# A new order of all five engines in a pipelined transformer block: one bank for y, one last residual per batch, output projection behind the score pair

**Profiler page.** One profiled execution on the slowest core, in us unless ns is written; L12 is line 12 of the kernel. 1 busy time (PEld: TensorE's weight loads), 2 busy tenths in 40 slices (PEclk: granted clock), 3 DMA queues, 4 the chain that ended last, 5 costly groups with the idle time before them and its releaser, 6 DMA issues.

```text
span 478.1 us, 7279 instructions
## 1 busy us (share of the span) xinstructions
PE 436.8 (91%) x2449; PEld 263.9 (55%) x2449; DVE 390.3 (82%) x1137; ACT 305.5 (64%) x694; POOL 310.7 (65%) x381
## 2 busy tenths in 40 slices
PE   3887999999999999999999999999999999986555
PEld 2453545656566574756565655647575656453424
DVE  3565379797998989897979899898989798987674
ACT  1374757686767868686867677686768676653322
POOL 5613466868768586877686785858776867464622
PEclk9898899999999999999999999999999999999797
DMA  4000000000101010101001010101010000000000
GB/s 111 22 1 23 0 24 0 25 21 1 45 2 45 0 45 1 45 1 43 3 1 45 0 47 0 45 0 46 0 46 1 15 10 0 23 1 22 1 22 22
DMA packets 18886, 9.65 MB, mean 20 GB/s; under 512 B 1121, under 2 KB 18850, under 8 KB 18850
## 3 DMA queue, kind: packets, MB, share of 16 engines
q1 hardware_dynamic: 18850, 9.20, 6.8%
HBM read 5.00 MB, written 4.19 MB: 19 GB/s over the span
## 4 chain that ended last, share of the span: by engine, by line
PE 73%; ACT 13%; DVE 8%; POOL 4%; issue 1%; SPq 1%; DMA 0%; ACTq 0%
PE ps_b L863 12%; PE ps_score L851 11%; PE ps_probsT L857 10%; PE ps_gate L880 6%; PE ps_up L894 5%; ACT probsT L387 5%; PE ps_up L884 4%; PE ps_gate L870 3%; ACT probs L382 3%; PE ps_b L894 3%; PE ps_up L843 3%; PE ps_gate L836 3%; PE ps_gate L894 3%; PE ps_up L889 2%; DVE neg_max L568 2%; DVE hid L619 2%
## 5 line engine op out<-in xcount | busy, mean ns | idle before, releaser
L382 ACT ACTIVATE probs<-ps_score,neg_max 128x512 f32<-128x512 f32 x128 | 87.6, 687 | 33.6 <-DVE neg_max L568 31.8
L568 DVE TENSOR_REDUCE neg_max<-ps_score 128x1 f32<-128x512 f32 x128 | 85.8, 684 | 24.7 <-PE ps_score L851 22.9
L857 PEld LDWEIGHTS ps_probsT<-ident,probs 128*128 128x128 f32 x512 | 58.6, 143 | 55.7 <-ACT probsT L387 23.1
L857 PE MATMUL ps_probsT<-ident,probs 128*128 128x128 f32 x512 | 79.6, 284 | 6.8 <-ACT probs L382 4.2
L293 POOL TENSOR_TENSOR hid_v<-hid_v,hid_shrunk 128x352 f32<-128x352 f32 x64 | 53.8, 851 | 41.5 <-DVE hid_v L637 41.5
L851 PE MATMUL ps_score<-kT,qT 64*128 64x512 f32 x256 | 74.5, 659 | 1.5 <-ACT probs L382 1.3
L387 ACT ACTIVATE probsT<-ps_probsT 128x512 f32<-128x512 f32 x128 | 72.9, 599 | 1.2 <-PE ps_probsT L857 1.0
L289 POOL TENSOR_TENSOR hid_v<-hid,hid_inv 128x352 f32<-128x352 f32 x64 | 53.5, 847 | 19.8 <-DVE hid_inv L630 19.8
L863 PE MATMUL ps_b<-probsT,v 128*64 128x512 f32 x256 | 58.5, 598 | 1.3 <-ACT probsT L387 0.7
L880 PE MATMUL ps_gate<-gateT,uT 128*128 128x352 f32 x128 | 50.6, 476 | 5.2 <-DVE gated L615 4.4
L401 ACT ACTIVATE tanh_g<-ps_gate 128x352 f32<-128x352 f32 x64 | 29.6, 462 | 38.1 <-PE ps_gate L880 38.1
(11 more groups left out here) (105 smaller groups left out, 838.3 us busy)
## 6 DMA issues: line engine op xcount, KB each, us to landing
x_in<-in_x SPq DMA_DIRECT2D x16, 256.0 KB, 3.1
out_x<-y SPq DMA_DIRECT2D x16, 256.0 KB, 2.4
fw<-in_w_down SPq DMA_DIRECT2D x1, 176.0 KB, 2.4
fw<-in_w_gate SPq DMA_DIRECT2D x2, 64.0 KB, 2.2
fw<-in_w_up SPq DMA_DIRECT2D x2, 64.0 KB, 2.1
w_raw<-in_wq_w SPq DMA_DIRECT2D x1, 64.0 KB
w_raw<-in_wk_w SPq DMA_DIRECT2D x1, 64.0 KB
w_raw<-in_wv_w SPq DMA_DIRECT2D x1, 64.0 KB
```

The costliest lines, as they stand in the source:

```text
L382: act.activation(probs[s][:, :], ps_score[s % H][:, :], ACT.Exp, bias=neg_max[:, s:s + 1], accum_out=row_sum[b % 2][:, s:s + 1]).then_inc( ...
L568: dve.tensor_reduce(neg_max[:, s:s + 1], ps_score[s % H][:, :], AX.X, ALU.max, negate=True).then_inc(max_done[s], 1)
L857: ins = pe.transpose(ps_pT[s][:, k * P:(k + 1) * P], probs[s][:, k * P:(k + 1) * P], ident[:, :])
```

**Old kernel.**

| what | value |
|---|---|
| median of three executions (lowest to highest) | 479.18 us (477.26 to 479.96) |
| profiled execution: time, span of the core | 480.01 us, 478.1 us |
| TensorE (PE) busy | 436.8 us, 91% of the span |
| VectorE (DVE) busy | 390.3 us, 82% |
| GpSimd (POOL), ScalarE (ACT) busy | 310.7 us (65%), 305.5 us (64%) |
| PE share of the chain that ended last | 73% |
| mean granted TensorE clock | 0.975 of full speed |

**Task.**

```python
x = x + attention(layernorm(x))          # q,k,v,o: 128x128 with biases, 2 heads, softmax over 512 keys
u = fp4(layernorm(x))                    # blocks of 16: scale = max|.|/6, round to {0,.5,1,1.5,2,3,4,6}
h = silu(u @ fp4(w_gate).T) * (u @ fp4(w_up).T)      # 512 x 352 a batch
x = x + fp4(h) @ fp4(w_down).T
```

**Modification.** The order of work of every engine within a step is written anew, and the steps are cut at another place (20 steps on the compute engines, before 20 or 21). The four shared banks are given out anew: the attention result, the gate product and the whole y of a batch (four tiles of 128 columns) share `ps_gate`; three of four transposed hidden tiles share `ps_b`. The last residual is one addition of 128x512 for each batch, before it was four of 128x128. The output projection follows directly on score pair 0 of the next batch, and the two hidden transposes that stood there come ahead of the scores. Row maxima 2 and 3, the second set of statistics, and the scores, transposes and exponentials of the first query tiles move from the head of one step to the end of the step before. Loads are issued one step later in the index, with the same wait. The cut diff has the banks, the residual, the end of VectorE's step and the second half of TensorE's step; the first half of the step holds the same calls in another order, and ScalarE and GpSimd are reordered in the same way.

```diff
@@ -140,10 +140,14 @@
         ps_gate = bank("ps_gate")
         ps_up = bank("ps_up")
 
-        ps_xT, ps_q, ps_k, ps_v = ps_a, ps_gate, ps_a, ps_up
-        ps_pT = (ps_probsT[1], ps_probsT[0], ps_probsT[1], ps_probsT[1], ps_probsT[0], ps_probsT[1], ps_probsT[0], ps_probsT[1])
-        ps_attn, ps_proj, ps_uT = ps_b, (ps_gate, ps_a), ps_b
-        ps_hT = (ps_up, ps_b, ps_gate, ps_up)
+        ps_s = (ps_score, ps_score, ps_score, ps_score)
+        ps_xT, ps_q, ps_k, ps_v = ps_a, ps_b, ps_a, ps_a
+        ps_pT = (ps_probsT[0], ps_probsT[0], ps_probsT[1], ps_probsT[1], ps_probsT[0], ps_probsT[1], ps_probsT[0], ps_probsT[1])
+        ps_attn, ps_proj, ps_uT = ps_gate, (ps_up, ps_a), ps_up
+        ps_g = (ps_gate, ps_gate, ps_gate, ps_gate)
+        ps_u = (ps_up, ps_up, ps_up, ps_up)
+        ps_hT = (ps_up, ps_b, ps_b, ps_b)
+        ps_y = ps_gate
 
...
 
-            def residual_out(b, t):
-                dve.tensor_tensor(y[b % 2][:, t, :], ps_hT[t][:, NC * P:NC * P + D], x_mid[b % 3][:, t, :],
-                                  ALU.add).then_inc(y_done[t], 1)
+            def residual_out(b):
+                dve.tensor_tensor(flat(y[b % 2][:, :, :]), ps_y[:, :], flat(x_mid[b % 3][:, :, :]), ALU.add).then_inc(y_done, 1)
 
...
                     u_unround(n - 3)
-                if has(4):
-                    wait(dve, hid_grid_done[2], 2 * (n - 4) + 1)
-                    unround_hidden(n - 4, 2)
-                if n == 1:
-                    round_ffn_weights(1)
                 if has(1):
                     wait(dve, score_psum[0], n)
-                    row_max(n - 1, 0)
+                    row_max(n - 1, 1)
                 if has(2):
                     wait(dve, proj_psum, n - 1)
                     if n == 2:
                         wait(dve, inv_sum_done, n - 1)
                     add_head0(n - 2)
                 if has(4):
-                    wait(dve, down_psum[1], n - 3)
+                    wait(dve, down_psum[3], n - 3)
                     if n in (17, 18, 19):
                         wait(dve, y_stored[(n - 6) % 2], stores(n - 6))
-                    residual_out(n - 4, 1)
-                    wait(dve, down_psum[0], n - 3)
-                    residual_out(n - 4, 0)
-                if has(1):
-                    wait(dve, score_psum[0], n)
-                    row_max(n - 1, 1)
-                if has(4):
-                    wait(dve, down_psum[2], n - 3)
-                    residual_out(n - 4, 2)
+                    residual_out(n - 4)
                 if n == 1:
                     round_ffn_weights(2)
-                if has(4):
-                    wait(dve, down_psum[3], n - 3)
-                    residual_out(n - 4, 3)
+                if n == 0:
+                    ffn_weight_scales()
                 if has(2):
                     wait(dve, half_done, n - 1)
                     add_head1(n - 2)
-                if has(3):
-                    wait(dve, tanh_done[0], n - 2)
-                    gate_times_tanh(n - 3, 0)
-
-            steps(step, oldest=4)
+                if has(1):
+                    wait(dve, score_psum[1], n)
+                    row_max(n - 1, 2)
+                    wait(dve, score_psum[1], n)
+                    row_max(n - 1, 3)
+                if has(2):
+                    wait(dve, x_mid_done, n - 1)
+                    stats_mid(n - 2)
+                if n == 0:
+                    round_ffn_weights(0)
+                if has(2):
+                    wait(dve, stats2_done, n - 1)
+                    moments_mid(n - 2)
+
+            steps(step, 0, 20)
 
...
@@ -891,7 +872,7 @@
 
             def down_product(b, t):
                 for c, (r0, rows) in enumerate(CHUNKS):
-                    ins = pe.matmul(ps_hT[t][:, NC * P:NC * P + D], hidT[t][0:rows, c, :], downT[0:rows, c, :],
+                    ins = pe.matmul(ps_y[:, t * P:(t + 1) * P], hidT[t][0:rows, c, :], downT[0:rows, c, :],
                                     start=(c == 0), stop=(c == NC - 1))
                 ins.then_inc(down_psum[t], 1)
 
@@ -907,122 +888,121 @@
...
-                if has(2):
-                    wait(pe, probsT_done[3], n - 1)
-                    transpose_probs(n - 2, 5)
-                if has(1):
+                if n == 2:
+                    transpose_ffn_weights()
+                if has(2):
+                    wait(pe, probsT_done[7], n - 1)
                     wait(pe, gated_done[3], n - 3)
+                    attend_values(n - 2)
+                if has(4):
+                    wait(pe, hid_fp4_done[0], n - 3)
+                    wait(pe, hid_done[3], n - 3)
+                    transpose_hidden(n - 4, 0)
+                    wait(pe, hid_fp4_done[1], n - 3)
+                    if n - 1 < B:
+                        wait(pe, q_done, n)
+                    transpose_hidden(n - 4, 1)
+                if has(1):
+                    wait(pe, k_done, n)
                     if n in (1, 2, 3):
-                        wait(pe, x_normT_done, n)
-                    project_q(n - 1)
-                if has(2):
-                    wait(pe, probs_done[6], n - 1)
-                    transpose_probs(n - 2, 6)
-                    wait(pe, probsT_done[5], n - 1)
-                    transpose_probs(n - 2, 7)
-                if has(1):
-                    wait(pe, hid_done[3], n - 3)
-                    if n in (1, 2, 3):
+                        wait(pe, q_done, n)
+                    scores(n - 1, 0)
+                if has(2):
+                    wait(pe, hidT_done[0], n - 3)
+                    if n in (2, 3):
+                        wait(pe, attn_done, n - 1)
+                    project_out(n - 2)
+                if has(4):
+                    wait(pe, hidT_done[0], n - 3)
+                    down_product(n - 4, 0)
+                    wait(pe, hid_fp4_done[2], n - 3)
+                    wait(pe, hidT_done[1], n - 3)
+                    transpose_hidden(n - 4, 2)
+                if has(1):
+                    wait(pe, probs_done[0], n)
+                    transpose_probs(n - 1, 0)
+                if has(4):
+                    wait(pe, hidT_done[1], n - 3)
+                    down_product(n - 4, 1)
+                    wait(pe, hid_fp4_done[3], n - 3)
+                    wait(pe, hidT_done[2], n - 3)
+                    transpose_hidden(n - 4, 3)
+                    wait(pe, hidT_done[2], n - 3)
+                    down_product(n - 4, 2)
+                if has(3):
+                    wait(pe, u_fp4_done, n - 2)
+                    if n - 2 < B:
+                        wait(pe, half_done, n - 1)
+                    transpose_u(n - 3)
+                if has(4):
+                    wait(pe, hidT_done[3], n - 3)
+                    down_product(n - 4, 3)
+                if has(1):
+                    wait(pe, probs_done[1], n)
+                    scores(n - 1, 1)
+                    wait(pe, probsT_done[0], n)
+                    transpose_probs(n - 1, 1)
+                if has(3):
+                    wait(pe, uT_done, n - 2)
+                    wait(pe, y_done, n - 3)
+                    gate_product(n - 3, 0)
+                if has(1):
+                    wait(pe, x_mid_done, n - 1)
+                    if n == 1:
                         wait(pe, x_normT_done, n)
                     project_v(n - 1)
-                if n == 2:
-                    transpose_ffn_weights()
-                if has(2):
-                    wait(pe, probsT_done[7], n - 1)
-                    attend_values(n - 2)
-                if has(1):
-                    wait(pe, q_done, n)
-                    scores(n - 1, 0)
-                if has(4):
-                    wait(pe, hid_fp4_done[1], n - 3)
-                    if n - 2 < B:
-                        wait(pe, attn_done, n - 1)
-                    transpose_hidden(n - 4, 1)
-                    wait(pe, hid_fp4_done[0], n - 3)
-                    transpose_hidden(n - 4, 0)
-                if has(2):
-                    wait(pe, attn_done, n - 1)
-                    project_out(n - 2)
-                if has(4):
-                    wait(pe, hidT_done[1], n - 3)
-                    down_product(n - 4, 1)
-
-            steps(step, oldest=5)
+                if has(3):
+                    wait(pe, uT_done, n - 2)
+                    up_product(n - 3, 0)
+
+            steps(step, 0, 20)
```

More of the change, by code:

```diff
@@ L207, in head_rows, with steps @@
             return slice(h * DH, (h + 1) * DH)
-        def steps(step, oldest):
-            for n in range(B + oldest):
+        def steps(step, first, end):
+            for n in range(first, end):
                 step(n, lambda age: 0 <= n - age < B)
@@ L237, in step @@
             def step(n, has):
+                if has(2) and n - 2 >= 2:
+                    wait(sp, x_bias_done, n - 3)
+                    load(n - 2)
                 if has(6):
-                    wait(sp, y_done[3], n - 5)
```

(223 more changed lines are left out.)

247 lines of the change are left out of this document (34 added, 213 removed).

**After the run.** Slower: a run takes 0.8% more time than it did.

| | before | after |
|---|---|---|
| median of nine executions (lowest to highest) | 477.26 us (476.52 to 479.96) | 481.98 us (481.13 to 482.43) |
| ratio over all executions (the two medians alone give 1.010) | | 1.008, 95% interval 1.0063 to 1.0097 |
| profiled execution: time, span | 480.01, 478.1 us | 481.91, 480.0 us |
| one period in the steady part | 26.12 us | 26.76 us |
| PE share of the chain that ended last | 73% | 43% |

(The profiled execution before was the slowest of its nine, so the two spans differ by less than the medians; the period is the cleaner measure.)

A forecast was written before the change was run, and what follows sets the result against it. It took TensorE to bound the kernel; 479.2 us less 5.4 for adjoining 64-row groups, with about 0.7 given back to small waits, made 474.5 us, between 466 and 486 (chances 0.55 faster, 0.16 same, 0.29 slower).

The forecast's parts named there:

- TensorE bounds, so only TensorE's own time counts, unless the new order makes it wait.: Steady part: TensorE, busy 290.97 of 292.00 us, sets the 26.12 us period; no matmul is removed, only their order changes.
- the allowance of 0.7 us: Whole kernel: about 0.7 us of the saving given back to small waits.
- A projection directly behind the scores saves 0.15 + 0.19 = 0.34 us a batch, 5.4 us in all.: TensorE: adjoining 64-row groups make a hidden transpose 0.15 us and the projection's first matmul 0.19 us cheaper, over 16 batches.
- The wide residual takes some 0.6 us a batch off VectorE, off the path.: VectorE: one gathered residual of perhaps 0.7 us replaces four operations of about 345 ns, without shortening the path.
- The strongest way to the other side: Gate product waits for the residual, v projection for four additions: TensorE loses 0.8 us a period, 487 us; slower 0.29.
- Start and drain unchanged, give or take 3 us.: Start and drain of the kernel, where latencies rule: taken as unchanged, within 3 us either way.

**Why the prediction was wrong.**

**The main cause of the slower time is a loop of waits through GpSimd's queue.** The new order on GpSimd puts the wait for the second moments of a batch (the statistics of x_mid) at the head of its step, ahead of the normalisation of the next x. GpSimd idles 4.73 us a period there, and then works in order: normalise u, normalise x (1.3 us for the deviation and 3.2 us), scale the hidden tiles. ScalarE rounds hidden tile 1 ahead of the copy that the attention products need, so TensorE waits, by way of ScalarE, for GpSimd: 15.6 us in 13 batches. The attention products lead to the output projection, the down products, the residual, x_mid and the next moments, and the loop closes at 26.76 us a period against 26.12 before. With the normalisation of x moved behind the rest of GpSimd's step, into the idle time, the kernel took 470.98 us. There the bias addition, which frees the buffer for the next load, came behind it and the load came late; with the bias addition ahead of it again, as the changed kernel has it, the kernel took 465.98 us and 25.34 us a period, all of it TensorE. So some 16 of the changed kernel's 481.98 us hang on where GpSimd normalises x.

Point by point:

- *"TensorE bounds, so only TensorE's own time counts, unless the new order makes it wait."* This is the step that failed, with the allowance of 0.7 us that the sum gave for such waits; the trace has 15.6 us. That TensorE was busy 290.97 of 292.00 us before showed that next to nothing held it in the old order. It says nothing of the new one, in which every engine's queue was rewritten. The sum has no term for GpSimd's order, where the work that used to fill a wait (1.19 us idle before) went behind that wait. Reading what each wait is followed by would have shown it. That 481.98 us lies between the 466 and 486 that were stated is luck: neither end was worked out from this loop.
- *A projection directly behind the scores saves 0.15 + 0.19 = 0.34 us a batch, 5.4 us in all.* Mis-sized: against the kernel before, 0.20 us came. The first piece of the projection fell from 0.30 to 0.10 us. The first hidden transpose was moved from behind the scores to behind the attention products, and costs 0.48 us there as well, so its 0.15 was not saved; 16 batches make about 3.2 us. Even this can show only once TensorE bounds. With x normalised in the idle time, putting one hidden transpose back between the scores and the projection cost 5.0 us (465.98 to 470.94 us), and its period, 25.70 us, is 0.36 us longer than the 25.34 without it: the 0.20, and 0.15 for that transpose, while the other one keeps its 0.48. The Trainium skill, "TensorEngine Tiling (Array Packing)", section Key Properties, says that a change of tiling mode drains TensorE. These 0.15 and 0.20 us, on an engine with no idle time, fit that; that a drain is what they are, no run shows. In the changed kernel as it stands the saving is only handed to the loop.
- *The wide residual takes some 0.6 us a batch off VectorE, off the path.* It took off less, and it stands on the path. Four additions of 0.28 to 0.29 us became one of 0.69 us, about 0.5 us less. But VectorE waits 1.88 us for the last down product, adds, and only then makes x_mid, maxima and statistics, 4.1 us in the loop. With x_mid made ahead of the residual, and nothing else changed, the kernel took 473.93 us, 8 us less. Nor did VectorE's busy time fall: 262.27/292 of 26.12 us is 23.5 us a period before, and 265.32/292 of 26.76 us is 24.3 us after, since one un-rounding operation a period takes 2.1 us, where the others take about 0.5.
- *The strongest way to the other side.* The prediction named the wait of the next gate product for the one residual and of the v projection for x_mid, at 487 us. The direction came, by another road: in the trace after, the residual ends at 251.26 us and the gate product begins at 252.01 directly behind a transpose; x_mid ends at 252.30 and the v projection begins at 252.61 directly behind the gate product. Neither held TensorE in the steady part (the gate product waited for the residual twice in the drain, 1.8 us in all). What the same operations delayed was the statistics for GpSimd.
- *Start and drain unchanged, give or take 3 us.* In the profiled executions the attention of batch 2 (counted from 0) came 3.4 us earlier (79.19 against 82.60 us), twelve periods lost 6.2 us, and from the attention of batch 14 to the end 0.9 us came back. The start is not a clean comparison: from 40 to 64 us the profile before had a granted clock of 0.86, the one after 1.00.

ScalarE's order alone was not the cause: with the copy put ahead of the rounding the wait before the attention products went, TensorE stopped 0.59 us for GpSimd at a hidden transpose just behind them, and the kernel took 478.87 us. The wait had only moved to a later operation of the same GpSimd queue, in part by way of a VectorE operation of 2.1 us.

What stays open: 25.34 us a period is 0.78 below the kernel before. The projection explains 0.20 of it (0.89 us from its first piece to the down products, where it was 1.09), and the four down products 0.17 (2.87 us, where they took 3.04). The rest, about 0.4 us, lies in other changes of order on TensorE and in a wait for ScalarE that the old order had, and was not taken apart. Nor was it tested what the new banks cost or save by themselves; with the normalisation moved they stay in place, and TensorE has no idle time.

**What to carry to other kernels.**

When an order is rewritten on all engines, the engine that bounded the old trace need not bound the new one: follow one full round of dependencies through every queue, and look at what stands behind each wait that comes late. Work that nothing needs soon belongs in front of or into such a wait, not behind it; but when it moves, look at what it releases too, here the buffer of the next load. If a fix only shifts the wait to the next operation of the same queue, suspect the queue as a whole and not the one swap.

**What the runs showed of the hardware.**

One VectorE operation on SBUF tiles, un-rounding 128x352, took 2.10 us in the kernel after, once in nearly every period, where the same operation took 0.47 us three microseconds later. While it ran, GpSimd did two operations back to back that read SBUF (VectorE, then GpSimd, of the kernel after, in order of time):

```profile
237.94 2.10 DVE L633 SCALAR_TENSOR_TENSOR hid_v<-hid_r,hid_v 128x352 f32<-128x352 bf16 x1
...
241.11 0.47 DVE L633 SCALAR_TENSOR_TENSOR hid_v<-hid_r,hid_v 128x352 f32<-128x352 bf16 x1
```

```profile
237.86 0.79 POOL L293 TENSOR_TENSOR hid_v<-hid,hid_inv 128x352 f32<-128x352 f32 x1
238.60 1.06 POOL L285 TENSOR_TENSOR u_v<-u,u_inv 128x512 f32<-128x512 f32 x1
```

It ended at 240.04 us, 0.38 after GpSimd's second operation. Two of the runs have the same: with ScalarE's copy moved ahead, 2.10 us and an end 0.39 us after the second operation; with x_mid made ahead of the residual, where it began 0.70 us into the first GpSimd operation and not 0.08, 1.48 us and 0.37. The Trainium skill, "SBUF — State Buffer", section "SBUF: two separate sides", says that a VectorE operation with two SBUF inputs and a GpSimd operation that reads SBUF exclude each other for a whole instruction. The trace agrees in that VectorE ended only behind GpSimd, and shows two GpSimd operations in a row going ahead of it. No run here took the overlap away by itself. With the normalisation of x moved into the idle time and the bias addition ahead of it, the longest of these 64 operations took 0.99 us, and the longest in the kernel before as well.
